# A fused attention and feed-forward kernel: earlier normalisation, row maxima turned by VectorE, heads folded four at a time

**Trace summary.** How to read it: one execution, slowest core, us unless ns; L and a number is a source line. 1 busy time by engine, 2 the same in 40 slices (tenths; PEclk the granted TensorE clock), 3 DMA queues, 4 the chain that set the end, 5 groups by cost and what they waited for, 6 DMA issues and landing times.

```text
span 1173.8 us, 26474 instructions; the slowest of 8 cores (1167.9 to 1173.8 us)
## 1 busy us (share of the span) xinstructions
PE 1057.7 (90%) x9528; PEld 742.0 (63%) x9528; DVE 1017.1 (87%) x1597; ACT 913.0 (78%) x2051; POOL 1044.2 (89%) x864
## 2 busy tenths in 40 slices
PE   4787817599999999999999999999999999999997
PEld 3443402376677677677777776666677677777785
DVE  5999852689999999999999999899899989999992
ACT  3597847568878978888888887887878978888863
POOL 4598977989999999999999999999999999999931
PEclk9888858889999999999999999999999999999998
DMA  8454572100111111111012114111011111101002
GB/s 214 130 144 105 159 201 74 47 11 29 36 38 36 30 40 33 34 30 45 26 45 85 40 56 117 30 31 40 31 38 36 36 35 34 32 24 41 2 2 73
DMA packets 88759, 67.15 MB, mean 57 GB/s; under 512 B 54366, under 2 KB 77364, under 8 KB 88628
## 3 DMA queue, kind: packets, MB, share of 16 engines
q1 hardware_dynamic: 88628, 65.45, 20.1%
HBM read 45.89 MB, written 19.53 MB: 56 GB/s over the span
## 4 chain that ended last, share of the span: by engine, by line
PE 60%; POOL 12%; ACT 10%; DVE 10%; issue 7%; DMA 1%; SPq 0%; ACTq 0%; DVEq 0%; POOLq 0%
PE rotating_ps L984 17%; PE out_ps L1002 8%; PE rotating_ps L988 7%; PE rotating_ps L969 7%; PE second_ps L1544 5%; PE second_ps L1674 4%; ACT weights_T L1063 4%; PE second_ps L1633 3%; PE second_ps L1717 2%; PE second_ps L1651 2%; DVE inverse_ps L1109 2%; POOL values L331 2%; ACT weights L1047 1%; DVE weights L1135 1%; PE second_ps L1622 1%
## 5 line engine op out<-in xcount | busy, mean ns | idle before, releaser
L1063 ACT ACTIVATE weights_T<-rotating_ps 128x512 f32<-128x512 f32 x512 | 318.1, 623 | 82.2 <-PE rotating_ps L988 79.0
L1047 ACT ACTIVATE weights<-rotating_ps 128x512 f32<-128x512 f32 x512 | 315.9, 623 | 53.7 <-PE rotating_ps L969 53.4
L984 PE MATMUL rotating_ps<-ident,weights 128*128 128x128 f32 x2048 | 322.5, 280 | 11.7 <-ACT weights_T L1063 9.4
L1219 POOL TENSOR_TENSOR pair<-weights 128x1024 f32<-128x1024 f32 x128 | 302.9, 2367 | 0.9 <-issue 0.9
L984 PEld LDWEIGHTS rotating_ps<-ident,weights 128*128 128x128 f32 x2048 | 239.3, 143 | 96.3 <-ACT weights_T L1063 35.7
L1135 DVE CUSTOM_DVE_ANT_1 weights<-weights,inverse_ps,row_top 128x1024 f32<-128x1024 f32 x192 | 244.9, 1276 | 14.0
L1109 DVE RECIPROCAL inverse_ps<-oct 128x256 f32<-128x256 f32 x128 | 224.7, 1755 | 34.5 <-POOL oct L1231 34.5
L969 PE MATMUL rotating_ps<-k_stack,q_stack 128*128 128x512 bf16 x512 | 195.4, 385 | 4.6 <-ACT weights L1047 3.0
L1209 POOL TENSOR_SCALAR weights<-weights 128x1536 f32<-128x1536 f32 x128 | 188.8, 1475 | 10.8
L988 PE MATMUL rotating_ps<-top_row,minus_ones 128*128 128x512 bf16 x512 | 194.8, 380 | 0.0
L1125 DVE TENSOR_TENSOR inverse_ps<-inverse_ps,pair 128x512 f32<-128x512 f32 x256 | 172.3, 693 | 2.2
(11 more groups left out here) (224 smaller groups left out, 1692.0 us busy)
## 6 DMA issues: line engine op xcount, KB each, us to landing
k_stack<-scratch_kstack SPq DMA_DIRECT2D x128, 96.0 KB, 2.3
scratch_values<-values SPq DMA_DIRECT2D x16, 512.0 KB, 3.4
head_values<-scratch_values SPq DMA_DIRECT2D x16, 512.0 KB, 3.6
scratch_kstack<-part SPq DMA_DIRECT2D x48, 128.0 KB
x_tiles<-in_x SPq DMA_DIRECT2D x8, 512.0 KB, 9.7
k_stack<-scratch_kstack SPq DMA_DIRECT2D x64, 64.0 KB, 2.3
f_wqkv<-in_wqkv SPq DMA_DIRECT2D x4, 768.0 KB, 7.9
f_w<-in_w SPq DMA_DIRECT2D x4, 682.0 KB
```

Source lines behind the costliest of these rows:

```text
L984: pe.matmul(out[:, j * P:(j + 1) * P], score_piece(t, 8 * n + g)[:, j * P:(j + 1) * P], const["ident"][:, :], start=(j == 0), stop=False, ...
L1047: act.activation(score_piece(t, 8 * n + j), bank(("S", 8 * n + j))[:, :], ACT.Square).then_inc(s["emptied"], 1)
L1063: act.activation(pt[m % NPT][:, :], bank(("T", m))[:, :], ACT.Exp).then_inc(s["emptied"], 1)
L1219: pool.tensor_tensor(p2[k % NPROD][:, :], d[:, 0:Q2], d[:, Q2:HALF], ALU.mult).then_inc(s["pairs"], 1)
```

**Old kernel.**

- time, median of 3: 1176.65 us (1175.02 to 1176.79)
- the profiled execution's own time: 1175.48 us
- its span: 1173.8 us (slowest core)
- PE busy: 1057.7 us (90%)
- POOL busy: 1044.2 us (89%)
- DVE busy: 1017.1 us (87%)
- ACT busy: 913.0 us (78%)
- chain that ended last: PE 60%, POOL 12%, ACT 10%, DVE 10%, issue 7%

**Task.**

```python
def yat(x, w, b, alpha):                       # D = 256
    dot = x @ w
    dist = sum(x * x, -1) + sum(w * w, 0) - 2 * dot
    return (dot * dot / (dist + 1e-5) + b) * (sqrt(D) / log(1 + D)) ** alpha

xn = layernorm(x)                              # x is 1 x 4096 x 256
q, k, v = yat(xn, wq, ..), yat(xn, wk, ..), yat(xn, wv, ..)   # 16 heads of 16
attn = einsum("bqhd,bkhd->bhqk", q, k)
sq = attn * attn
w = softmax(sq / (|q|^2 + |k|^2 of the row - 2 * sq + 1e-5))
attention = einsum("bhqk,bkhd->bqhd", w, v) @ wo + bo
out = x + attention + ffn(xn)   # ffn: 2 layers, shifted tokens, local attention of
                                # 8 heads of 64 with a window of 128, gated GELU
```

**Patch.** It has three parts. In the first stage, the statistics, factors and normalisation go group by group; `rstd` is one power on GpSimd instead of thirteen operations, the scale factors are one power on GpSimd instead of eighteen operations on VectorE, the row norms are worked out from `rstd` on GpSimd instead of squared and summed on ScalarE, the squared weights are added in halves on GpSimd ahead of their sums on TensorE, TensorE turns group 0 before these sums, and the constants of the feed-forward branch are set after the last unit. In the second stage, the row maxima go no longer through TensorE and a rotating bank: ScalarE spreads high and low part over four column groups of a 128x128 tile, and one VectorE transpose (in 32x32 blocks) turns it. The third part folds the four tiles of a head in one go, after the last of them, with one copy out. The tables of places for the feed-forward pieces are new numbers throughout (left out here), and `split_high` writes to a tile of its own.

```diff
+STATS_STEPS = TG + 2
+NORMALISED_AT = {START[g]: g + 2 for g in range(1, NG - 2)}
...
-    def row_factors(batch):
-
-        tiles, base = slice(*(TG * g for g in BATCHES[batch])), RSQRT_OPS * batch
-        pool.wait_ge(s["stats"], stats_done(batch + 1))
-        rsqrt_guess(pool, t["rstd"][:, tiles], t["mv"][:, tiles, 1], s["rstd"])
-        rsqrt_rounds(pool, t["rstd"][:, tiles], t["mv"][:, tiles, 1], t["tmp"][:, tiles], s["rstd"], base, range(3))
+    def row_factors(g):
+
+        tiles = slice(TG * g, TG * (g + 1))
+        rstd, xsq = t["rstd"][:, tiles], t["xsq"][:, tiles]
+        pool.wait_ge(s["stats"], STATS_STEPS * (g + 1))
+        pool.tensor_tensor(rstd, t["mv"][:, tiles, 1], t["minus_half"][:, :], ALU.pow).then_inc(s["rstd"], 1)
+        pool.wait_ge(s["rstd"], g + 1)
+        pool.tensor_tensor(xsq, rstd, rstd, ALU.mult).then_inc(s["x_rsq"], 1)
+        pool.wait_ge(s["x_rsq"], g + 1)
+        pool.tensor_scalar(xsq, xsq, -D * EPS, float(D), ALU.mult, ALU.add).then_inc(s["x_norm"], 1)
+
+    def bases():
+
+        pool.memset(t["minus_half"][:, :], -0.5)
+        pool.memset(t["base"][:, :], float(np.sqrt(np.float32(D)) / np.log(np.float32(1 + D)))).then_inc(s["power"], 1)
+        pool.wait_ge(s["power"], 1)
+
+    def weight_halves():
+
+        for i, n in enumerate("qkv"):
+            pool.wait_ge(s["w_squares"], i + 1)
+            wsq = t["wsq"][n]
+            pool.tensor_tensor(wsq[:, 0, :], wsq[:, 0, :], wsq[:, 1, :], ALU.add).then_inc(s["w_halves"], 1)
+
+    def scales():
+
+        alpha = t["alpha"]
+        pool.wait_ge(s["alphas"], 16 * 3)
+        pool.tensor_scalar(alpha[:, 3:4], alpha[:, 2:3], 0.5, None, ALU.mult).then_inc(s["power"], 1)
+        pool.wait_ge(s["power"], 2)
+        pool.tensor_tensor(t["scale"][:, :], t["base"][:, :], alpha[:, :], ALU.pow).then_inc(s["power"], 1)
...
     head_select()
     set_attend_constants(pool, const, tc, a)
+    bases()
     row_factors(0)
+    weight_halves()
+    scales()
+    head_spread()
+    row_factors(1)
     filler = vaug[:, :, :, :, :].rearrange("p b h t d -> p (b h t) d")
     pool.memset(filler[:, :, DH:DH + 1], 1.0)
     pool.memset(filler[:, :, DH + 1:VW], 0.0).then_inc(s["filled"], 1)
-    row_factors(1)
-    head_spread()
-    set_ffn_constants(pool, fw, fs)
     for m in range(NU + 4):
...
+        if m == 1:
             row_factors(2)
+        if m + 1 in NORMALISED_AT:
+            row_factors(NORMALISED_AT[m + 1])
...
+    set_ffn_constants(pool, fw, fs)
...
-    row_stats(0, 0)
-    scales()
+    row_stats(0)
     normalise(0)
-    row_stats(1, 1)
-    row_stats(2, 1)
+    row_stats(1)
     weight_sums()
     normalise(1)
...
+        if m == 0:
+            row_stats(2)
         if m == 2:
             normalise(2)
-        if m in START and 3 <= UNITS[m][0] + 2 < NG:
-            normalise(UNITS[m][0] + 2)
+        if m + 2 in NORMALISED_AT:
+            row_stats(NORMALISED_AT[m + 2])
+        if m in NORMALISED_AT:
+            normalise(NORMALISED_AT[m])
...
-    def row_norms(g):
-
-        for i in range(g * TG, (g + 1) * TG):
-            act.wait_ge(s["normed"], i + 1)
-            if i >= 2:
-                act.wait_ge(s["x_norm"], i - 1)
-            act.activation(t["sq_junk"][:, i % 2, :], x[:, i, :], ACT.Square,
-                           accum_out=t["xsq"][:, i:i + 1]).then_inc(s["x_norm"], 1)
...
-        pe.wait_ge(s["w_squares"], 3)
         for i, n in enumerate("qk"):
+            pe.wait_ge(s["w_halves"], i + 1)
             for c in range(DC):
-                for kc in range(DC):
-                    pe.matmul(t["sum_ps"][:, 16 * (i * DC + c):16 * (i * DC + c) + 1], wsq[n][:, kc, c * P:(c + 1) * P],
-                              ones[:, 0:1], start=(kc == 0), stop=(kc == DC - 1))
+                pe.matmul(t["sum_ps"][:, 16 * (i * DC + c):16 * (i * DC + c) + 1], wsq[n][:, 0, c * P:(c + 1) * P],
+                          ones[:, 0:1], start=True, stop=True)
 
     def value_weight_norms():
 
-        for kc in range(DC):
-            mm = pe.matmul(t["norm_ps"][:, 0:D], ones[:, :], wsq["v"][:, kc, :], start=(kc == 0), stop=(kc == DC - 1))
-        mm.then_inc(s["w_sums_ps"], 1)
+        pe.wait_ge(s["w_halves"], 3)
+        pe.matmul(t["norm_ps"][:, 0:D], ones[:, :], wsq["v"][:, 0, :], start=True, stop=True).then_inc(s["w_sums_ps"], 1)
...
+    turn(0)
     weight_norms()
-    turn(0)
...
-ROW, TURN, WEIGH = 11, 12, 14
+LAID, TURNED, TURN, WEIGH = 9, 10, 12, 14
...
+def folds(st):
+
+    n = (st - FOLD) // 8
+    return n // NT if piece(st - FOLD) and (st - FOLD) % 8 == 0 and n % NT == NT - 1 else None
+
+
 def slot_table():
 
     order = [("S", m) for m in range(SCORES)]
     for st in range(STEPS):
-        order += [("M", (st - ROW) // 8)] if piece(st - ROW) and (st - ROW) % 8 == 0 else []
         order += [("T", st - TURN)] if piece(st - TURN) else []
         order += [("S", st + SCORES)] if piece(st + SCORES) else []
-        order += [("F", (st - FOLD) // 8)] if piece(st - FOLD) and (st - FOLD) % 8 == 0 else []
+        order += [("F", folds(st))] if folds(st) is not None else []
...
-    pool.memset(t["minus"][:, :], 0.0).then_inc(s["consts_set"], 1)
-    pool.wait_ge(s["consts_set"], 1)
-    pool.memset(t["minus"][0:2, :], -1.0).then_inc(s["consts_set"], 1)
+    pool.memset(t["minus"][:, :], -1.0).then_inc(s["consts_set"], 1)
+    block = t["block"][:, :]
+    pool.memset(block, 1.0).then_inc(s["blocks_set"], 1)
+    pool.wait_ge(s["blocks_set"], 1)
+    pool.affine_select(out=block, in_=block, compare_op=ALU.is_ge, fill=0.0, base=0,
+                       pattern=[[-VW, P // VW]], channel_multiplier=1).then_inc(s["blocks_set"], 1)
+    pool.wait_ge(s["blocks_set"], 2)
+    pool.affine_select(out=block, in_=block, compare_op=ALU.is_ge, fill=0.0, base=VW - 1,
+                       pattern=[[VW, P // VW]], channel_multiplier=-1).then_inc(s["blocks_set"], 1)
...
-            "oT": [sb(f"out_T{i}", [P, P]) for i in range(2)],
+            "oT": sb("out_T", [P, NT + 1, P]),
...
-    def row_of_tops(n):
-
-        out = bank(("M", n))
-        if n == 0:
-            pe.wait_ge(s["consts_set"], 4 + P // VW)
-        pe.wait_ge(s["top_parts"], n + 1)
-        pe.matmul(out[:, 0:P], t["mp"][n % 2][:, :], t["ident16"][:, :], start=True, stop=True).then_inc(s["filled"], 1)
-
     def turn(n, g):
 
         out = bank(("T", 8 * n + g))
+        if g == 0:
+            pe.wait_ge(s["top"], 4 * n + 4)
         for j in range(4):
             pe.matmul(out[:, j * P:(j + 1) * P], score_piece(t, 8 * n + g)[:, j * P:(j + 1) * P], const["ident"][:, :],
                       start=(j == 0), stop=False, is_transpose=True, skip_group_check=True)
+        if n == 0 and g == 0:
+            pe.wait_ge(s["consts_set"], 3 + P // VW)
         if g == 0:
-            pe.wait_ge(s["emptied"], SLOT["M", n] + 1)
+            pe.wait_ge(s["top_rows"], n + 1)
...
-    def fold_out(n):
-
-        out = bank(("F", n))
-        pe.wait_ge(s["out_taken"], n + 1)
-        pe.matmul(out[:, 0:DH + 1], oT[n % 2][:, :], t["fold"][:, 0:DH + 1],
-                  start=True, stop=True).then_inc(s["filled"], 1)
+    def fold_out(h):
+
+        out = bank(("F", h))
+        pe.wait_ge(s["out_taken"], NT * (h + 1))
+        for i in range(NT):
+            mm = pe.matmul(out[:, i * (DH + 1):(i + 1) * (DH + 1)], oT[:, (h * NT + i) % (NT + 1), :], t["fold"][:, 0:DH + 1],
+                           start=True, stop=True)
+        mm.then_inc(s["filled"], 1)
...
-    def copy_row(n):
-        act.activation(t["mrow"][n % 2][:, :], bank(("M", n))[:, 0:P], ACT.Copy).then_inc(s["emptied"], 1)
+    def spread_tops(n):
+
+        act.wait_ge(s["top_parts"], n + 1)
+        if n == 0:
+            act.wait_ge(s["blocks_set"], 3)
+        if n >= 2:
+            act.wait_ge(s["top_rows"], n - 1)
+        spread = t["mp"][n % 2][:, :].rearrange("p (j c) -> p j c", c=VW)
+        for i, part in enumerate((t["top"][:, n % 4, 3:4], t["low"][n % 2][:, :])):
+            act.activation(spread[:, :, i], t["block"][:, :], ACT.Copy, scale=part).then_inc(s["tops_spread"], 1)
...
-    def keep_out(n):
-        h, tile = divmod(n, NT)
-        act.activation(keep["heads"][:, tile, h, :], bank(("F", n))[:, 0:DH + 1], ACT.Copy).then_inc(s["emptied"], 1)
-
-    act.wait_ge(s["consts_set"], 4 + P // VW)
+        if n > NT:
+            act.wait_ge(s["filled"], SLOT["F", (n - NT - 1) // NT] + 1)
+        act.activation(oT[:, n % (NT + 1), :], ops[:, 0:P], ACT.Copy).then_inc(s["out_taken"], 1)
+
+    def keep_out(h):
+        act.activation(keep["heads"][:, :, h, :], bank(("F", h))[:, 0:NT * (DH + 1)].rearrange("p (t d) -> p t d", t=NT),
+                       ACT.Copy).then_inc(s["emptied"], 1)
...
     def split_high(n):
 
-        mp, high = t["mp"][n % 2], top[:, n % 4, 3:4]
         dve.wait_ge(s["top"], 4 * n + 4)
-        if n == 0:
-            dve.wait_ge(s["consts_set"], 1)
+        if n:
+            dve.wait_ge(s["top_parts"], n)
```

(148 more changed lines are left out.)

**Forecast.** TensorE was taken to set the attention stage's pace, and one chain to lead to the unit loop in the opening. The sum was 1176.65 - 7 (opening) - 2.5 (attention stage) = 1167 us, range 1156 to 1176.

**Effect.** The edit hardly moved the run time (-0.25%).

The changed kernel takes 1172.95 us (median of 21 runs) where the kernel before takes 1176.82 us (median of 21): a ratio of 0.9975, with a 95% interval of 0.9964 to 0.9986. It is faster by a quarter of a per cent, about 3 to 4 us, where 9.7 us were forecast.

A forecast was written before the change was run, and what follows sets the result against it.

The forecast's parts named there:

- TensorE is the limit of the attention stage: Attention stage: TensorE, busy 333.6 us of 340, sets the pace; GpSimd is busy 325, VectorE 317, ScalarE 287.
- Normalisation starts 6 us earlier, the first pairs 9 us earlier: Opening: normalisation starts near 10.7 us instead of 17.0, and the unit loop gains another 3 us at the pairs.
- The long power on VectorE: Opening: group 0's variances are ready at 9.5 us, but normalisation waits until 17.0 because VectorE first works this power.
- A power on four columns takes 0.7 to 1 us: First stage, GpSimd: a 128x4 power was estimated at a quarter of the 2.92 us for 128x16.
- Of the 9 us, 7 reach the end: First stage: of 9 us gained, 2 are taken back, about 7 remain, and nothing later should wait for a fixed moment.
- The constants between the stages take part of the 2 us: Between the stages: the moved feed-forward constants, with per-group powers on a busy GpSimd, cost 2 us of the opening's gain.
- The attention stage gains 2.5 us: Attention stage: the net of the removed matmul, ScalarE's work, the transpose and the batched folds is 2.5 us.
- The matmul of the maxima: Attention stage, TensorE: removing this 220 ns matmul per tile gives back perhaps a third, 64 x 0.07 = 4.5 us.
- the small loss that was forecast: Attention stage: batched folds lose a little, as four weight loads stand in a row with little to hide behind.
- The transpose of 0.3 us per tile is absorbed by VectorE's idle time: Attention stage: the transpose adds 19 us in all to VectorE, idle 23 us in each 340, so most is absorbed.
- ScalarE's two narrow activations are about even with the saved copies: Attention stage: two narrow activations replace ScalarE's 295 ns copy, about even with the saved fold copies.
- Maxima that pass three in-order engines could hold TensorE up by 19 us: Attention stage rival: TensorE waits 0.3 us per tile for its maxima, giving 1186 us; chance of slower 0.11.

**Why the prediction was wrong.**

The direction was right and the size was not: 9.7 us were forecast, and the ratio of 0.9975 is 2.9 us of 1176.8. The range of 1156 to 1176 held the time, in part by luck, since the two terms of the sum missed in opposite directions. The main cause is that the first stage brought nothing where it was to bring 7 us: with its new first stage alone the kernel measured 1.0019 of before (0.9995 to 1.0043), and with its new attention stage alone 0.9929 (0.9905 to 0.9954). The changed kernel has a lead of 8.3 us when the unit loop starts and none when it ends, for VectorE, which fills the loop, has 7.4 us more to do in it; and then a store slowed by its new address makes the attention stage start 4.3 us late.

- **TensorE is the limit of the attention stage.** Right: it is busy 334.6 of 340 us after, 333.6 before.
- **Normalisation starts 6 us earlier, the first pairs 9 us earlier.** Right, a little high: 10.4 us where it was 17.0, and pairs at 22.4 us where they were at 30.7, on the median core. The long power on VectorE was named as the whole reason for the old wait; 2.4 us of it were a wait for the load of the exponents.
- **A power on four columns takes 0.7 to 1 us.** Right, at the upper end: 1.03 us.
- **Of the 9 us, 7 reach the end, for only 2 us go to the powers and the constants, and nothing later waits for a fixed moment.** This step failed, and it is the largest miss. A lead is worth what it is with the same work done behind it. The old order had the statistics of two more groups of rows done before the first pairs; the new one does them in the unit loop, which VectorE fills to all but 6 to 7 us. Between first and last pairs VectorE is busy 127.5 us, before 120.1, and the last pairs start at 156.5 us, before 156.3. Of the 7.4 us about 3.4 are eight more tiles of statistics with their aggregation, 1.8 the additions to the variances that run six times instead of once, 1.5 longer normalisations and 0.6 one more distance. The normalisations are the same instructions in the same number. One takes 0.40 us while GpSimd is idle, and 1.2 us or more beside some of its operations; over all cores 86 of 256 took that long, before 53. The Trainium skill's "SBUF — State Buffer", section "Who interferes with whom", says that VectorE in its two-port modes, which this operation can enter, and GpSimd share a pair of ports that one of them holds for a whole instruction; the durations here agree, 0.40 and 1.24 us for the same instruction. A kernel with the statistics moved back ahead of the loop was not run, so that this work is what used the lead up is read from VectorE's times: its busy and idle time in the loop grew by 8.2 us, and the lead was 8.3.
- **The constants between the stages take part of the 2 us.** They cost nothing there: on the core looked at they end 5 us before the load that GpSimd waits for. With them set ahead of the loop again and nothing else changed, the kernel took 1.0023 of before (0.9999 to 1.0047), 5 to 6 us more than the changed kernel.
- **The step from 9 to 7 us missed a second loss, which the diff does not show at all.** Tiles removed and added ahead of the values' tile moved it to 64 bytes past a multiple of 256, and its store of 256-byte pieces lands in 4.9 us instead of 3.4. The next store on SyncE's queue is held up 2.75 us instead of 1.0. At the end of the stage that queue is full and carries the chain, so the first attention square came 4.3 us later than before. With 192 bytes of padding and nothing else, it came at 178.3 us instead of 182.3, and the kernel took 0.9952 of before (0.9927 to 0.9976). This is the shown cause of the late first square; that it costs the whole kernel as much is not shown, as that interval overlaps the changed kernel's 0.9964 to 0.9986. The Trainium skill's "DMA: Bandwidth & Descriptors", section "How a descriptor splits into AXI transactions", says that each transaction must start at a multiple of 256 bytes, and that a piece which starts elsewhere has its first one begin at the multiple below; by that a 256-byte piece at 64 past takes two where an aligned one takes one. The landing times here, 4.9 and 3.4 us, agree with a dearer read.
- **The attention stage gains 2.5 us.** This term was too small: alone the new stage gains 8.4 us (0.9929 of 1178.3, with an interval of 5.4 to 11.2 us), and in its profiled execution 4.5 us from the first square to the end. Its squares take 926.5 us, before 935.8, but the tail behind them takes 61.0 us, before 56.2. The matmul of the maxima was priced at 4.5 us, and that was right: the time in which TensorE did it and nothing that had started before it was 4.6 us. The folds took TensorE 1.4 us more, counted the same way (14.4 us, before 13.0), the small loss that was forecast. What was not in the sum is, from the first square to the end, 3.8 us less in the turning of the weights and 2.5 us less idle time, against 3.3 us more in feed-forward and other matmuls and 2.0 us more in the scores. (These are means over the cores whose trace has all matmuls of the scores.) In the middle of the stage (squares 96 to 480) the time fell by 17 us, of which 11.7 us are feed-forward matmuls that now stand elsewhere, and the rest of the stage and the tail took 12 to 13 us of that back. Which of the maxima, the folds and the places is worth how much was not tried on the chip and stays open.
- **The transpose of 0.3 us per tile is absorbed by VectorE's idle time.** Right: 307 ns, and TensorE's idle time in squares 96 to 480 is 16.1 us, before 17.6.
- **ScalarE's two narrow activations are about even with the saved copies.** Not quite: 660 ns per tile stand against 295 ns and the saved copies of the folds, and ScalarE is busy 734 of 860 us with the new attention stage alone, before 723. It is on no path here.
- **Maxima that pass three in-order engines could hold TensorE up by 19 us.** Did not happen: VectorE and ScalarE each wait about 10 us for the other, TensorE does not.

**What to carry to other kernels.**

A lead at the start of a stage is no gain until the work that is left behind it is compared: list what the old order had already done by that moment, and take what the engine that fills the loop now has to do in addition off the lead. After any change of a tile list, compare the landing times of the DMAs that were not touched; a store of 256-byte pieces deserved a start on a multiple of 256 here. Set-up work of an engine is free where that engine waits for a DMA, here between two stages. When work is moved between stages, read the gain from the first of them to the end of the kernel: a stage that got 9.3 us shorter here left a tail 4.8 us longer.

**What the runs showed of the hardware.**

- The same store of 512 KB in 256-byte pieces lands in about 3.3 us when its queue had a gap before it and its source starts on a multiple of 256 bytes, and in about 4.55 us when it starts 64 bytes past one (medians).
- An issue on SyncE's queue ahead of the attention stage mostly takes 0.57 to 0.62 us. Right behind the values' store it takes 0.8 to 1.1 us in most cases when the queue had a gap before that store (1.1 to 1.4 us in the changed kernel), and 1.9 to 4.1 us when it had none. In the changed kernel four issues thus fill 5.1 us (160.26 to 165.36 us on core 7), and the queue is full.
- A power on GpSimd takes 1.03 us for 128x4, 1.67 us for 128x8 and 2.93 us for 128x16.
- The same normalisation of 128x256 on VectorE takes 0.40 us while GpSimd is idle and 1.24 us beside some of GpSimd's operations.
- An activation of 128x4 whose factor is a column took 330 ns, more than a copy of 128x128 from PSUM (295 ns): narrow work on ScalarE is not cheap.
